# A graph layer with routed experts: groups of six chunks instead of seven, the experts' units inside the edge loop, and a last tile that runs all experts itself

## The edit

A group has six chunks in place of seven, in three windows of two chunks; there are 66 iterations, 7 beside the attention products and 59 with steps. A plan on each engine (a step number and registers that say until when each part runs) replaces the tile counter. Its steps: tiles as before, pairs in steps 10 to 49, then a step that closes the tiles but one, one that opens the singles, and 6 steps of four single units each (24 instead of 26), all allowed inside the edge loop. The last tile is left out of the routing: once the edges are done it runs its node chain, the shared expert and all eight experts one after another on its own 128 rows, with gates that are zero where an expert wasn't chosen, and weights in four buffers. The three groups that would hold nothing but padding are not gathered.

```diff
-U = 7
+U = 6
...
+PADG = (NG * U * P - EDGES) // (U * P)
...
-PAIRS = NT + 1 - FIRST
-REST = NT * TOPK - 2 * PAIRS
-STEPS = (REST * P + E * (P - 1)) // P
-STEPS += STEPS % 2
+TILES = NT - 1
+HOLD = TILES - 1
+GO = HOLD + 3
+CLOSE = GO + 1
+BLANK = CLOSE + 1
+OPEN = BLANK + 1
+SINGLE = OPEN + 1
+PAIRS = GO - FIRST
+REST = TILES * TOPK - 2 * PAIRS
+EACH = 4
+STEPS = -(-((REST * P + E * (P - 1)) // P) // EACH) * EACH
+TOTAL = SINGLE + STEPS // EACH
+assert TOTAL < 64
...
+WIN = 32
+Q = U // 2
+QW = Q * WIN
+PARTS = [(2 * j, 2 * j + 1) for j in range(Q)]
...
+class Plan:
+    def __init__(self, eng, **parts):
+        self.eng, self.parts = eng, parts
+        self.n, self.p, self.q, self.i, self.now, self.touched = (
+            eng.alloc_register(n) for n in ("step", "tile", "second", "singles", "now", "touched"))
+        self.last_pair, self.open, self.single = (eng.alloc_register(n) for n in ("last_pair", "open", "single"))
+        for r, v in ((self.n, 0), (self.p, 0), (self.q, 1), (self.i, 0),
+                     (self.last_pair, GO - 1), (self.open, OPEN), (self.single, SINGLE)):
+            eng.reg_mov(r, v)
+        self.until = {}
+        for name, spans in parts.items():
+            self.until[name] = eng.alloc_register(f"until_{name}")
+            eng.reg_mov(self.until[name], spans[0][1] if spans[0][0] == 0 else 0)
+    def look(self, touched):
+        self.eng.reg_mov(self.touched, touched)
+        self.eng.reg_mov(self.now, BLANK)
+        with self.eng.If_lt(self.n, self.touched):
+            self.eng.reg_mov(self.now, self.n)
+    def rest(self):
+        return self.eng.Fori(self.eng.snap(self.n, min_val=0, max_val=TOTAL), TOTAL)
+    def left(self):
+        self.eng.reg_mov(self.now, self.n)
+        return self.eng.If_lt(self.n, TOTAL)
+    def during(self, name):
+        return self.eng.If_lt(self.now, self.until[name])
+    def opening(self):
+        return self.eng.If_eq(self.now, OPEN)
+    def singles(self):
+        return self.eng.If_lt(self.open, self.now)
+    def tile(self):
+        return self.eng.snap(self.p, min_val=0, max_val=NT - 1)
...
+    def start(self, marks):
+        for name, spans in self.parts.items():
+            for at, end in spans:
+                if at in marks:
+                    with self.eng.If_eq(self.n, at):
+                        self.eng.reg_mov(self.until[name], end)
+    def advance(self):
+        eng = self.eng
+        with eng.If_lt(self.now, self.until["first"]):
+            eng.reg_add(self.p, self.p, 1)
+        with eng.If_lt(self.now, self.until["second"]):
+            eng.reg_add(self.q, self.q, 1)
+        eng.reg_add(self.n, self.n, 1)
+        with eng.If_lt(self.n, FIRST + 2):
+            self.start(range(1, FIRST + 2))
+        with eng.If_lt(self.last_pair, self.n):
+            self.start((GO, CLOSE))
+            with eng.If_eq(self.n, BLANK):
+                eng.reg_mov(self.n, OPEN)
+                self.start((OPEN,))
+            with eng.If_lt(self.single, self.n):
+                eng.reg_add(self.i, self.i, 1)
...
+FIRSTS = ((0, HOLD), (GO, GO + 1))
+SECONDS = ((1, HOLD + 1), (CLOSE, CLOSE + 1))
+PAIRING = ((FIRST, GO),)
+PICKING = ((PICK, GO - 1),)
+ADDING = ((FIRST + 1, GO + 1),)
+SPREADING = ((2, HOLD + 2), (OPEN, OPEN + 1))
...
+        own_up, own_down = [w1p_s[0], w1p_s[1]], [w2p_s[0], w2p_s[1]]
+        for h in range(2):
+            own_up.append(late[:, tab_at:tab_at + KD * F].rearrange("p (k f) -> p k f", f=F))
+            own_down.append(late[:, tab_at + KD * F:tab_at + 2 * KD * F].rearrange("p (j d) -> p j d", d=D))
+            tab_at += 2 * KD * F
...
+            for below, steps in ((2, GO - HOLD), (1, TOTAL - CLOSE)):
+                own.step(V.tensor_scalar(word, touch, float(below), float(WIDE * steps), ALU.is_lt, ALU.mult))
+                own.step(V.tensor_tensor(other, other, word, ALU.add))
...
+            def add_single(k):
+                pool.wait_ge(S["const"], 3)
+                pool.wait_ge(S[f"yg{k}"], units)
+                pool.wait_ge(S["scat"], added)
+                pool.wait_ge(S["ost"], 16 * (TILES + 1))
+                pool.indirect_dma_start(out=out, out_offset=IND(ap=stok_s[k][:, 0:1], axis=0),
+                                        in_=yg_s[k], in_offset=None, compute_op=ALU.add).then_inc(S["scat"], 16)
+                pool.reg_add(added, added, 16)
...
+            def step(gather):
                 for b in range(RING):
-                    if edges is not None:
+                    if gather:
                         gather_edges(b)
-                    if b == 1 and second:
-                        with pool.If_lt(unpaired, turn):
+                    if b == 1:
+                        with plan.during("add"):
                             pool.reg_add(pairs, pairs, 1)
                             pool.reg_add(stored, stored, 16)
                             add_pair(0)
-                    if b == 2 and second:
-                        with pool.If_lt(one, turn):
+                    if b == 2:
+                        with plan.during("spread"):
                             scatter_slots()
-                        with pool.If_lt(unpaired, turn):
+                        with plan.during("add"):
                             add_pair(1)
-                            pool.reg_add(pairs32, pairs32, 32)
-                if edges is not None:
-                    pool.reg_add(turn16, turn16, 16)
-                pool.reg_add(turn, turn, 1)
+                            pool.reg_add(added, added, 32)
+                    with pool.If_lt(plan.single, plan.now):
+                        add_single(b)
+                with pool.If_lt(plan.single, plan.now):
+                    pool.reg_add(units, units, 1)
+                if gather:
+                    next_turn()
...
-                def first_half():
+                sum_group(0)
+                with plan.during("pair"):
                     for j in range(4):
                         pair_up(p, j)
                     place_group(0)
-                    transpose_xf(p)
+                    with plan.during("second"):
+                        transpose_xf(q)
                     for j in (4, 5):
                         pair_up(p, j)
                     for j in (0, 1):
-                        pair_down(p, j)
-                    logits(p)
+                        pair_down(q, j)
+                    with plan.during("second"):
+                        logits(q)
                     for j in (6, 7):
                         pair_up(p, j)
...
+            def opening():
+                transposes(0, 0, 1)
+                ready(0, 0, 1)
+                for j in range(HALF):
+                    up(0, 0, j)
+            def single(i, k):
+                h = k % 2
+                s, n = i * EACH + k, i * (EACH // 2) + k // 2
+                pe.wait_ge(S["const"], 3)
+                transposes(s + 1, 1 - h, n + 1 + h)
+                for j in range(HALF, KF):
+                    up(s, h, j)
+                pe.wait_ge(S[f"yg{(k + 2) % EACH}"], i + (2 if k >= 2 else 1))
+                pe.wait_ge(S[f"w2p{h}"], 16 * n + 16)
+                for j in range(KF):
+                    if j == HALF:
+                        ready(s + 1, 1 - h, n + 1 + h)
+                        for j2 in range(HALF):
+                            up(s + 1, 1 - h, j2)
+                    pe.wait_ge(S["ygl"], s * KF + j + 1)
+                    m = mm(y_bank[h], hid_s[:, j, :], w2p_s[1 - h][:, j, :],
+                           start=j == 0, stop=j == KF - 1)
+                    if j == KF - 1:
+                        m.then_inc(S["yy"], 1)
+            def step(edges):
+                with plan.singles():
+                    i = plan.part()
+                    for k in range(EACH):
+                        if edges is not None:
+                            aggregate(edges, k)
+                        if k == 0:
+                            with pe.If_lt(plan.i, 1):
+                                opening()
+                        single(i, k)
+                        if edges is not None:
+                            place(edges, k)
+                with pe.Else():
+                    node(edges)
+            with pe.Fori(KI, NI) as it:
+                edges = begin(it)
+                plan.look(edges[1])
+                step(edges)
+                plan.after()
+            with plan.rest():
+                with plan.left():
+                    step(None)
+                    plan.advance()
+            def own_up_product(m, j):
+                for k in range(KD):
+                    weights = own_up[OWN[(m - 1) % 4]] if m else w1s_s
+                    r = mm(h_one[j], weights[:, k, j * P:(j + 1) * P], xft_s[:, k, :], start=k == 0, stop=k == KD - 1)
+                r.then_inc(S["lh"], 1)
+            def own_down_product(m, j):
+                pe.wait_ge(S["lgl"], m * KF + j + 1)
```

(243 more changed lines are left out.)

703 lines of the change are left out of this document (312 added, 391 removed).

## What the kernel has to compute

```python
xn = layernorm(x)
msg = segment_sum(xn[src], dst); cnt = segment_sum(1, dst)
mean = msg / max(cnt, 1)
gnn = relu(relu(mean @ W_l.T + b_l + xn @ W_r.T) @ W_ln.T + xn)
mix = linear attention of xn over all nodes (k.T v over all rows first), then gelu(.. @ w1 + b1) @ w2 + b2 + xn
x2 = x + gnn + mix
xf = layernorm(x2)
shared = gelu(xf @ W1s + b1s) @ W2s + b2s            # 256 -> 1024 -> 256
rw = softmax(xf @ Wr); topw, topi = top_k(rw, 2); topw /= topw.sum()
routed = sum over the 2 chosen of 8 experts e: topw_e * (gelu(xf @ W1p[e] + b1p[e]) @ W2p[e] + b2p[e])
out = x2 + shared + routed
```

## Where the time went without the edit

| | before |
|---|---|
| median of 3 runs | 3206.03 us (3200.83 to 3208.75) |
| the profiled execution | 3206.98 us, span 3205.2 us |
| TensorE (PE) busy | 2304.1 us, 72%, x12774 |
| weight loads (PEld) | 1748.7 us, 55% |
| VectorE (DVE) | 1038.4 us, 32% |
| ScalarE (ACT) | 810.1 us, 25% |
| GpSimd (POOL) | 1793.7 us, 56%, x1790 |
| DMA | 408.02 MB, mean 127 GB/s |

### Profiler output for the unedited kernel

How to read it: one execution, slowest core, us unless ns; L and a number is a source line. 1 busy time by engine, 2 the same in 40 slices (tenths; PEclk the granted TensorE clock), 3 DMA queues, 4 the chain that set the end, 5 groups by cost and what they waited for, 6 DMA issues and landing times.

```text
span 3205.2 us, 53730 instructions
## 1 busy us (share of the span) xinstructions
PE 2304.1 (72%) x12774; PEld 1748.7 (55%) x12775; DVE 1038.4 (32%) x3927; ACT 810.1 (25%) x1916; POOL 1793.7 (56%) x1790
## 2 busy tenths in 40 slices
PE   0667656656677777777777777777877777877898
PEld 0333334544456565556565655565655565655787
DVE  7434423223233233333333333332333333333221
ACT  3233312211222222222222222222222222222332
POOL 4566556666655656565656565656565656563221
PEclk9888757767788888888888888888888898888999
DMA  7323323333444444444444444454444454443675
GB/s 233 105 85 90 96 78 93 90 93 94 121 118 146 116 147 116 146 117 145 117 145 117 147 117 145 116 147 116 147 116 147 116 147 117 145 118 107 184 212 140
DMA packets 257543, 408.02 MB, mean 127 GB/s; under 512 B 70081, under 2 KB 188033, under 8 KB 256866
## 3 DMA queue, kind: packets, MB, share of 16 engines
q0 software_dynamic: 95360, 232.54, 26.9%
q1 hardware_dynamic: 155506, 166.45, 16.3%
q10 hardware_dynamic: 6384, 6.42, 0.6%
HBM read 364.26 MB, written 41.01 MB: 126 GB/s over the span
## 4 chain that ended last, share of the span: by engine, by line
PE 41%; issue 27%; another core or an unknown queue 11%; DVE 9%; DVEq 5%; ACT 3%; DMA 3%; SPq 1%; ACTq 0%; POOL 0%; POOLq 0%
PE p_h L1662 7%; PE p_y L1705 7%; PE p_agg L1469 6%; PE p_agg L1505 3%; PE p_a L1652 2%; PE p_h L1834 2%; PE p_h L1694 2%; PE p_y L1668 2%; PE p_t L1508 2%; PE p_a L1694 1%; ACT work L725 1%; PE p_agg L1860 1%; PE p_y L1860 1%; DMA region<-in_x 1%
## 5 line engine op out<-in xcount | busy, mean ns | idle before, releaser
L544 POOL DMA_INDIRECT region<-xn_d,idx_s x1568 | 1506.5, 961 | 895.7 <-issue 455.1
L1469 PE MATMUL p_agg<-region,winhot 128*32 128x258 f32 x3136 | 363.3, 453 | 158.7 <-issue 154.7
L725 ACT ACTIVATE work<-p_h,b1s_s 128x128 f32<-128x128 f32 x392 | 112.1, 369 | 1024.4 <-remote 821.5
L1505 PE MATMUL p_agg<-part_s,placehot 128*128 128x258 f32 x448 | 180.8, 492 | 237.0 <-DVE part_s L990 169.3
L1705 PE MATMUL p_y<-region 128*128 128x256 f32 x1280 | 318.4, 400 | 0.0
L1469 PEld LDWEIGHTS p_agg<-region,winhot 128*32 128x32 f32 x3136 | 123.0, 120 | 341.9 <-issue 306.1
L1662 PE MATMUL p_h<-xft_s,w1s_s 128*128 128x128 f32 x1568 | 250.0, 317 | 66.4 <-issue 66.1
L1705 PEld LDWEIGHTS p_y<-region 128*128 128x128 f32 x1280 | 254.1, 201 | 53.5 <-ACT region L706 14.1
L1662 PEld LDWEIGHTS p_h<-xft_s,w1s_s 128*128 128x128 f32 x1568 | 242.0, 235 | 71.5 <-issue 67.5
L1694 PE MATMUL p_h<-wkv_s,region 128*128 128x256 f32 x960 | 236.8, 398 | 26.1 <-issue 24.6
L1505 PEld LDWEIGHTS p_agg<-part_s,placehot 128*128 128x128 f32 x448 | 88.4, 230 | 289.8 <-DVE part_s L990 201.5
(11 more groups left out here) (277 smaller groups left out, 3211.5 us busy)
## 6 DMA issues: line engine op xcount, KB each, us to landing
region<-in_w1p SPq DMA_DIRECT2D x56, 1024.0 KB
region<-in_w2p SPq DMA_DIRECT2D x56, 1024.0 KB
region<-xn_d,idx_s POOLq DMA_INDIRECT x1568
rows_s<-slot_d SPq DMA_DIRECT2D x40, 258.0 KB
region<-in_x SPq DMA_DIRECT2D x7, 896.0 KB, 5.2
xn_d<-region ACTq DMA_DIRECT2D x7, 896.0 KB, 8.2
rows<-in_x SPq DMA_DIRECT2D x49, 128.0 KB
xnr_s<-xn_d SPq DMA_DIRECT2D x49, 128.0 KB
```

The lines of the kernel that those rows point to most:

```text
L544: pool.indirect_dma_start(out=ring[b][:, u, 0:D], out_offset=None, in_=xn_d, in_offset=IND(ap=idx_s[b][:, u:u + 1], axis=0)).then_inc(s_ro ...
L725: nc.scalar.activation(hid_s[:, j, :], h_one[j], ACT.Gelu, bias=b1s_s[:, j:j + 1]).then_inc(S["gl"], 1)
L1469: m = mm(p_win[j * WIN:(j + 1) * WIN, :], winhot[:, b % 2, PARTS[j][r], :], ring[b][:, PARTS[j][r], :], start=r == 0, stop=r == len(PARTS[ ...
L1505: mm(p_place, placehot[:, b % 2, :], part_s[:, :], start=True, stop=True).then_inc(S["placed"], 1)
```

## Forecast, written ahead of the run

TensorE's chain was taken to bound steps with a pair. 415 + 445 + 2040 + 115 + 275 gave 3290 us at the edges' end; the last tile's 95 made 3385, lowered to 3350 us; range 3140 to 3470.

## Measured

New time over old: 1.0217, so slower.

The changed kernel takes 3276.75 us (median, 3273.55 to 3286.3) against 3208.05 us for the kernel before on the same chip: ratio 1.0217, 95% interval 1.0202 to 1.0233. It is 2.2% slower. The prediction was 3350 us, so it had the way right and about twice the size.

A forecast was written before the change was run, and what follows sets the result against it.

The forecast's parts named there:

- the step of the prediction that failed: Tile's step with a pair: set by TensorE's chain, not GpSimd; four chunks fewer take only 1 to 2 us off, 52 us.
- The rival: Edge loop: GpSimd's gathers pace steps, about 46 us each, 59 of them 2715, kernel near 3130 us; faster by over 0.3%: 0.20.
- Forty steps with a pair: Middle of the edge loop: 52 us each, less for the last ones that have no tile, about 2040 us.
- the first one: First iterations, 150 gathers instead of 196: the first tile's L1240 comes at about 415 us instead of 449.8.
- 14 us for the last tile: After the edges: the last tile's chain and nine passes at roughly 7.5 us cost another 95 us.
- the six iterations with singles: End of the edge loop: four singles with 24 chunks and their placing about 46 us, six such steps 275 us.
- The last 35 us: Whole kernel: raw sum 3385 lowered to 3350 us, since waits between engines may shrink together with the groups.
- The first tile's mark: End of the first iterations: L1240 of the first tile falls from 449.8 to about 415 us.
- the steps without a pair: First ten tile steps: each falls from 47.3 to about 44.5 us, ten together 445 us.
- the three short steps between the pairs and the singles: Edge loop after the pairs: three short steps at 38 us, together 115 us.

## Looking back

### Why the prediction had the way right and the size wrong

**The outcome, and its cause.** The change is 2.2% slower (ratio 1.0217) because the 3.1% that it wins by running single units beside the gathers is less than what its two parts cost. Groups of six alone, with the old order of work, cost 2.2% (1.0219). The plan of steps with the last tile's eight experts, with groups of seven, where no single falls inside the edge loop, costs 3.5% (1.0347); of the 102 us that its tail is longer, 76 us are the last tile, which runs its nine passes with nothing beside them. Together and with the singles held behind the edges the parts cost 5.3% (1.0531), close to the sum of 5.7. Letting the singles run inside the loop brings that to 1.0217. Neither part can be judged alone: with the new plan, groups of six are the better choice (1.0217 against 1.0347), as only with 66 iterations do the singles find edges to run beside.

**What paces a step: the step of the prediction that failed.** The prediction said that GpSimd waits some 11 us in a step with a pair and so isn't the limit, that TensorE's chain is, and that four chunks fewer of 28 take only 1 to 2 us off the 53.5 us; it put the step at 52 us. It measured 48.2 us. In the kernel before, leaving out one of seven gathers took the step to 48.3 us and the whole kernel from 3245.5 to 2936.0 us, while on the same chip leaving out one of seven sums gave 54.1 us a step and 3259.9 us in all. So the gathers pace it, 1.38 us each. The waits that were read as slack were 12.2 us a step with all gathers and 12.2 with a seventh of them removed: they are hand-overs inside the same loop (GpSimd may gather a group only once an earlier one has been summed, and scatters only when the routing of the tile before has been worked out). What shrank when gathers were removed were TensorE's waits, from 12.9 to 8.8 us a step. Which hand-over closes the loop was not singled out.

**The rival.** The prediction itself named the other case, steps paced by gathers at about 46 us each, and put it at 3130 us. That was the right mechanism with a time of its own that was too low: 3130 is the start at 415 and 59 steps, 2715 us, and leaves out the last tile, which the same prediction puts at 95 us; and the 59 steps, from 385.4 to about 3190 us, took 47.5 us on the mean: a step with a pair 47.9, the first iteration with singles 84.1.

**What the failed step was worth.** The terms of the forecast added up to 3385 us, and the profiled execution spans 3271.0, 114 less. Forty steps with a pair were put at 2040 us and took 1916 us, from 826.8 to 2743.2: 124 us too much. Two more terms were too high, by 32 us, as the first one ran to a mark late in the first tile's step (417.7) and not to that step's start (385.4), and by 14 us for the last tile. In the other direction the six iterations with singles were put at 275 us and took some 334: they take 50 us and not 46, and the first takes 84.1. The prediction had no term for the wait at their opening, a run of DMA issues that stands in SyncE's queue ahead of the next index loads, so that GpSimd waits 39.4 us for one of them. So these 59 us hid nearly half of the main error. The last 35 us, from 3385 to the 3350 that was said, were taken off because the waits might shrink together with the groups. GpSimd's waits are 12.6 us a step with groups of six alone and 11.6 in the changed kernel, against 12.2 before; no run shows 35 us of that kind, and that the forecast came nearer by them is luck.

**What held.** The first tile's mark was put at 415 us and stands at 417.7; the steps without a pair at 44.5 us and take (821.8 - 417.7) / 9 = 44.9; the three short steps between the pairs and the singles at 115 us and take 113.0 (2743.2 to 2856.2).

**Why a shorter step did not make it faster.** The number of gathers is fixed (1568 before, 1566 after), so a group of six only spreads them over more iterations: a step loses 5 us and ten more iterations come, of which each must still gather its 24 chunks. With groups of six alone an iteration with edges alone takes 35.1 us, where its gathers are 24 x 1.255 = 30.1; about 5 us are something else, in waits of GpSimd for a releaser that the profile doesn't name (5.9 us an iteration). Ten times 5 is 50 us, and this kernel also gathers 16 padding chunks more, at 1.38 us each 22 us. That makes 72 us against the measured 74 (3319.2 - 3245.5; the interval of the ratio is 57 to 85 us). The sum is an estimate, as the 5 us are read from one stage, but it needs nothing more than the added iterations.

**Why the hidden singles win only 3.1%.** Four singles alone take 30 us, and beside the gathers they add 50.1 - 36.3 = 14 us to an iteration. Six such iterations hide about 97 us, by this estimate, and the 3.1% are some 100 us. The opening's stall is paid either way: 27.7 us of TensorE's time where nothing runs beside it.

**Table loads were no part of it.** The conditional parts made ScalarE load a table 542 times, against 209 with one small Gelu moved out of its condition, and its busy time was 1326.7 us against 885.0; the ratio to the kernel before was 1.0217 and 1.0216. The Trainium skill, "ScalarE activation tables: per-element evaluation and per-set limits", section "Table sets in the compiler and the runtime", says that the loads are placed per block. The trace agrees, with loads at eleven lines of the step with the Gelu in its condition and at four with it outside.

### What to carry to other kernels

A wait of an engine in a loop of several engines is no proof that it isn't the one that paces: take a piece of its own work away and see whether the period follows. Where the slow resource has a fixed amount of work, cutting it into smaller pieces shortens the step and lengthens the loop, and pays only if something else moves into the added iterations; count what each added iteration costs beyond its share of that work. A long one-time sequence of DMA issues had better not stand in one piece ahead of the loads that feed the pacing engine: here that cost a wait of 39.4 us, though no run moved the sequence to show what is won.

### What the runs showed of the hardware that was not expected

An indirect gather of 128 rows holds GpSimd 0.95 us and the next follows 0.30 us later, 1.25 us in all; taken out of the kernel, 224 of them gave back 1.38 us each, though GpSimd was busy only 56% of the span and waited about 12 us in each step with a pair.

333 table loads of 1283 ns, some 430 us of ScalarE's time in the middle of a chain of small activations, came and went with no change of the time outside its interval (ratios 1.0217 and 1.0216).
